# Weights' work of the first stage spread over its tiles, and unread TensorE products at stage starts, stage ends and in the roots' chains

## What was changed

`keep_clock(pe, n, out)` issues n products of the identity with 256 columns of `xT` into a PSUM bank whose content nobody reads. It is called with 5 at the end of `project0`, with 4 at the start and 4 at the end of each `mix`, and in `Roots.on_tensor` with 4 before and 4 after the wait for the square root. In `begin` the 17 one-column bias products, before all ahead of tile 20, come two per tile from tile 12; VectorE's six scalings come one per tile from tile 24 and its 17 bias additions four per tile from tile 30, before all ahead of tile 24; the centring products come from tile 40 instead of 32.

```diff
+    def keep_clock(self, pe, n, out):
+        for _ in range(n):
+            pe.matmul(out[:, 0:N], self.ident[:, :], self.xT[:, 0:N], start=True, stop=True)
...
-    AT_ZC, AT_BIAS, AT_SCALE, AT_CUTS, AT_CUTS_KEPT = 16, 20, 24, 32, 34
+    AT_ZC, AT_BIAS, AT_SCALE, AT_SHIFT, AT_CUTS, AT_CUTS_KEPT = 14, 12, 24, 30, 40, 42
...
             for t in range(NT):
-                if t == AT_BIAS:
-                    biases()
+                for n in range(max(2 * (t - AT_BIAS), 0), min(2 * (t - AT_BIAS) + 2, len(FOLDED))):
+                    bias(n)
+                if 2 * (t - AT_BIAS) == len(FOLDED) + 1:
+                    turn_zc()
...
-                if t == AT_SCALE:
-                    scale()
+                if AT_SCALE <= t < AT_SCALE + len(FOLDS):
+                    scale(t - AT_SCALE)
+                for n in range(max(4 * (t - AT_SHIFT), 0), min(4 * (t - AT_SHIFT) + 4, len(FOLDED))):
+                    shift(n)
+                if t == AT_SHIFT + 4:
+                    place()
...
# project0, TensorE, after its last product
+            pe.wait_ge(two, DUOS - 1)
+            core.keep_clock(pe, 5, bank[0])
...
# mix, TensorE, ahead of its first instruction and after its last
+            core.keep_clock(pe, 4, bank[7])
...
             product(channels - 1)
+            core.keep_clock(pe, 4, bank[7])
...
# Roots; called by finish and finish_out just ahead of first_factors
+    def on_tensor(self, pe):
+        self.core.keep_clock(pe, 4, self.core.bank[7])
+        pe.wait_ge(self.rooted, 1)
+        self.core.keep_clock(pe, 4, self.core.bank[7])
```

More of the change, by code:

```diff
@@ L322, in turn, with bias, turn_zc @@
                 mm.then_inc(turned, 1)
[L324 to L330, removed]
+            def bias(n):
+                if n == 0:
+                    pe.wait_ge(weights_in, 48)
+                name, _, shift = FOLDED[n]
+                rows = slice(0, C if name in STACKED else P)
+                pe.matmul(bank[BANKS][:, n:n + 1], w(name)[rows, :], col(shift)[rows, :], start=True,
+                          stop=True).then_inc(bias_mm, 1)
+            def turn_zc():
                 pe.wait_ge(zc_made, 1)
@@ L355, in _, with scale, shift, place @@
         def _(dve):
[L356 to L365, removed]
+            def scale(f):
+                names, _, factor, _, _ = FOLDS[f]
+                if f == 0:
+                    dve.wait_ge(bias_mm, len(FOLDED))
+                dve.tensor_scalar(columns(names), columns(names), col(factor), None, ALU.mult).then_inc(scaled, 1)
+            def shift(n):
+                b = FOLDED[n][1]
+                if b:
+                    made = dve.tensor_tensor(core.bias[:, n:n + 1], bank[BANKS][:, n:n + 1], col(b), ALU.add)
+                else:
+                    made = dve.tensor_copy(core.bias[:, n:n + 1], bank[BANKS][:, n:n + 1])
+                made.then_inc(bias_sb, 1)
+            def place():
                 dve.wait_ge(zc_mm, 1)
@@ L1474, in unit @@
                         gate_product(t, w("wg"), columns(t))
+            roots.on_tensor(pe)
             for made in roots.first_factors(pe, nq, FAC):
```

## What the kernel has to compute

```python
# layer 0; layers 1 to 3 have the same stages with other widths and masks
def _L0_conv_ref(x, ...):
    a = jax.nn.sigmoid((x @ Wa1 + ba1) * (x @ Wa2 + ba2))
    b = jax.nn.sigmoid((x @ Wb1 + bb1) * (x @ Wb2 + bb2))
    g = jax.nn.sigmoid(x @ Wg + bg)
    z = jnp.einsum('bikc,bkjc->bijc', a, b)
    return g * (_ln(z, ln2_g, ln2_b) @ Wz + bz)

x = x + _L0_conv_ref(_gn(x), ...)   # _gn: 32 groups of 2 channels
x = x + _L1_conv_ref(_gn(x), ...)
```

## Where the time went without the edit

| what | before |
|---|---|
| median of 3 runs | 1588.93 us (1588.11 to 1591.24) |
| profiled execution, its own time | 1591.19 us |
| span of the profiled execution | 1589.4 us |
| mean granted TensorE clock | 0.94 of full |
| busy share PE / DVE / ACT / POOL | 85% / 77% / 62% / 28% |
| last tile of the first stage on VectorE ends about | 65.8 us |

### One profiled run, no edit

The page is one execution under the profiler, slowest core; times in us unless marked ns, Lnnn a source line. Parts: engine busy times, 40 slices in busy tenths (PEclk is TensorE's granted clock), DMA queues, the critical chain, the costliest instruction groups (busy, mean ns, idle before and its releaser), DMA issues. The chain is left out here.

```text
span 1589.4 us, 26467 instructions
## 1 busy us (share of the span) xinstructions
PE 1357.7 (85%) x9025; PEld 750.7 (47%) x9025; DVE 1217.4 (77%) x2069; ACT 978.3 (62%) x1578; POOL 447.3 (28%) x387
## 2 busy tenths in 40 slices
PE   5767797878796997799979998898889979995987
PEld 5516332222583442345559997222245537772443
DVE  5644787699699886789957777997689968997664
ACT  4675588634344787677846665356768856662555
POOL 5400397320000893310000000685320000002665
PEclk9898898999898998999989999898999989996999
DMA  9368210056785220489988886794168989996998
GB/s 352 121 193 298 92 54 1 1 160 199 257 291 199 94 80 1 144 293 342 339 314 305 302 305 229 273 375 173 38 267 343 345 326 382 418 401 212 381 392 313
DMA packets 152692, 381.60 MB, mean 240 GB/s; under 512 B 15728, under 2 KB 15984, under 8 KB 152432
## 3 DMA queue, kind: packets, MB, share of 16 engines
q1 hardware_dynamic: 140176, 356.64, 61.8%
q10 hardware_dynamic: 12384, 23.28, 3.9%
HBM read 191.11 MB, written 188.74 MB: 239 GB/s over the span
## 5 line engine op out<-in xcount | busy, mean ns | idle before, releaser
L1162 PE MATMUL banks<-work 128*128 128x256 f32 x1408 | 335.5, 386 | 21.8 <-DVE work L1233 11.9
L1162 PEld LDWEIGHTS banks<-work 128*128 128x128 f32 x1408 | 262.3, 195 | 68.5 <-issue 16.7
L714 PE MATMUL banks<-work,w 64*64 64x512 f32 x2048 | 265.4, 609 | 12.5 <-DVE work L941 9.7
L1514 POOL TENSOR_TENSOR xT<-xT,work 128x512 f32<-128x512 f32 x192 | 241.0, 1271 | 60.0 <-DVE work L1563 56.6
L941 DVE SCALAR_TENSOR_TENSOR work<-banks,bias,work 128x512 f32<-128x512 f32 x256 | 188.5, 748 | 39.7 <-PE banks L714 33.0
L830 ACT ACTIVATE work<-banks,bias 128x512 f32<-128x512 f32 x256 | 171.7, 685 | 57.8 <-PE banks L714 57.7
L1192 ACT COPY work<-banks 128x512 f32<-128x512 f32 x176 | 103.1, 586 | 145.2 <-PE banks L1162 141.6
L714 PEld LDWEIGHTS banks<-work,w 64*64 64x64 f32 x2048 | 105.0, 135 | 129.7 <-DVE work L941 80.2
L1331 POOL MEMSET work<- 32x2048 bf16 x4 | 7.2, 1799 | 563.6 <-issue 466.7
L1259 DVE TENSOR_TENSOR work<-work 128x512 f32<-128x512 f32 x176 | 120.9, 687 | 58.3 <-ACT work L1192 57.2
L1563 DVE SCALAR_TENSOR_TENSOR work<-banks,bias,work 128x512 f32<-128x512 f32 x192 | 141.9, 747 | 30.2 <-ACT work L1488 15.1
(11 more groups left out here) (168 smaller groups left out, 2161.9 us busy)
## 6 DMA issues: line engine op xcount, KB each, us to landing
hidden_rows<-work SPq DMA_DIRECT2D x128, 512.0 KB, 4.0
work<-hidden_rows SPq DMA_DIRECT2D x120, 512.0 KB, 6.8
products<-work SPq DMA_DIRECT2D x88, 512.0 KB, 4.0
work<-products SPq DMA_DIRECT2D x88, 512.0 KB, 5.0
work<-gate_rows SPq DMA_DIRECT2D x64, 512.0 KB, 5.7
work<-hidden SPq DMA_DIRECT2D x40, 512.0 KB, 6.1
work<-in_x SPq DMA_DIRECT2D x32, 512.0 KB, 4.7
gate_rows<-work SPq DMA_DIRECT2D x32, 512.0 KB, 3.3
```

The source lines that it names most:

```text
L714: mm = pe.matmul(out[side, :], w(name)[rows, side], h[rows, t % H, :], start=True, stop=True)
L1162: mm = pe.matmul(ZB[c % 2][:, r * N:r * N + N], a[:, kk, rows_of(r, c)], x[:, kk, :], start=(kk == 0), stop=(kk == 1))
L1514: pool.tensor_tensor(columns(t), columns(t), term[:, t % RING, :], ALU.add).then_inc(x_sb, 1)
```

## Forecast, written ahead of the run

It took the first stage as bound by four nearly equal engines, and later places by TensorE's low clock after waits. 4 + 1.8 + 4.5 + 3.5 - 1 = 12.8 us off 1588.9, less some DMA loss, gave 1577.0 us, between 1569.5 and 1584.0.

## Timing with the edit

About level: a run takes 0.46% less time than it did.

| what | before | after |
|---|---|---|
| median | 1588.93 us (5 runs) | 1581.05 us (5 runs, 1579.79 to 1581.71) |
| ratio | | 0.9954, 95% interval 0.9942 to 0.9966 |
| profiled execution, own time / span | 1591.19 / 1589.4 us | 1581.19 / 1579.4 us |
| mean granted TensorE clock | 0.940 | 0.955 |

The account below looks back on a forecast made before the run.

Parts of the forecast that it names:

- the forecast 12 us: Whole kernel: the gain from 1588.9 to the predicted 1577 us, after some of the first stage's head start is lost to DMA.
- Spreading the first stage is worth 4 us of 7.5 us of holes: First stage: six banks and six buffers absorb the spread pieces, saving 4 of VectorE's 7.5 us of idle holes.
- 1.8 us in layer 0's finish and 1.5 us in each of the others: Finishes: unread products avoid TensorE's slow clock, saving 1.8 us in layer 0, 1.5 us each in the other three.
- the 6.3: Four finishes: the whole gain in us that the prediction expected there from unread products around the roots.
- 1.5 us in mix 0 and 2 us in mix 1, nothing in mixes 2 and 3: Mix starts: full clock saves 1.5 us and 2 us; in mixes 2 and 3 late loads let the clock fall again.
- The added products cost 1 us where they end last: Unread products: they fit into waits, with 1 us charged where they end last.
- 9.8 of the 12.8 us of the sum: Finishes and mix starts: unread products' gains of 1.8, 4.5 and 3.5 us, within a total of 12.8 us.

## Review

### Why the prediction was right on the direction and the range, and off in its sum

The kernel went from 1588.93 to 1581.05 us, 7.9 us less, inside the forecast range of 1569.5 to 1584.0 us but a third short of the forecast 12 us.

**The main cause is the first stage, and in it the placing of TensorE's 17 bias products.** In one block they take TensorE for 4.2 us (34 passes), VectorE waits 2.9 us for a tile, and TensorE then works on at a low clock (0.65 of full from 28 to 32 us). Two per tile, they leave pauses of 0.3 to 0.4 us and the clock stays at full speed. With the first stage's change and no unread products the kernel took 0.9964 of the time before (0.9945 to 0.9983), and the stage ended at 62.5 us in place of 66.8. With those bias products put back into one block, and all else of that kernel kept, the stage ended at 65.9 us and the kernel took 0.9999 of the time before (0.9979 to 1.0019). In the five traces with the block VectorE's hole behind it is 2.9 to 4.8 us; in the three without it none there is over 0.42 us. The block itself makes the hole: VectorE goes on 0.6 us after its end, and behind that its pauses are of 0.15 us, although the clock is low. The clock matters where it falls within the block: in the one trace in which it did, the block took 5.5 us in place of 4.2 and the hole was 4.8.

**"Spreading the first stage is worth 4 us of 7.5 us of holes": right in kind, and its size was met partly by chance.** The stage ended 4.7 us sooner. VectorE's holes shrank by 3.0 us of this (7.5 to 4.5), not by 4. Its first tile came 0.6 us sooner by the loads, and over eight traces that moment lies between 12.5 and 13.1 us whatever the kernel. The remaining 1.1 us lie in VectorE's own busy stretches, most of it in the scalings: the six took 3.8 us before, but also only 3.1 us when they stood in one block and just the bias products were spread, so it is not their spreading that shortened them, and why they were shorter is open. Of the holes that stay, 1.63 + 0.23 + 0.67 + 0.54 us lie at the centring products, which were to stay; the first and third of them follow waits of TensorE for ScalarE's copies. That spreading VectorE's work would help as well was assumed without a distinction, and no gain from it was found: with that work in one block and the bias products spread, the stage ended at 62.6 us. VectorE is what the stage runs on, and an engine that is the limit loses nothing by taking its own work at once, while a block on TensorE starves it.

**"1.8 us in layer 0's finish and 1.5 us in each of the others": this step failed.** It took for granted that unread products around the root would leave the clock at full speed for the real work. They hold it through the wait. But TensorE then rests 1.9 us until the first part of the reciprocal is there, makes factors in short pieces, and the clock falls just as the gate and output products begin (0.57 in the four us from 176). From the reciprocal to the third output tile the changed kernel was 1.2, 1.0 and 0.3 us faster than the trace of before in layers 0 to 2 and not at all in layer 3, 2.5 us of the 6.3. Against the mean of five traces without these products it is 1.5 us: layer 0's 1.2 is clear of their spread, layer 1's only just, and layer 2's lies within it. With only these products added the time was 1.0006 of before (0.9983 to 1.0030), and the same measure gained nothing against that mean. With eight products after the root in place of four, the rest was filled and the gain in that measure was 4.0 us against the mean, 5.0 against the one trace; the time, 0.9979 (0.9956 to 1.0003), does not settle that it reaches the end.

**"1.5 us in mix 0 and 2 us in mix 1, nothing in mixes 2 and 3": not borne out.** Mix 0 began 1.0 us slower in the changed kernel, its first product at the low clock (3.62 us); its 11.5 us lie within the 10.3 to 12.4 us of the seven other traces, so they decide nothing. Mix 1 was 3.7 us shorter from its start to its first sum, but that is not the products' doing alone: with only the products at the mixes' starts the same stretch took 14.6 us, longer than the 13.7 before, and the time was 0.9992 of before (0.9967 to 1.0016). They raise the clock, and the next wait for a load (1.8 us there) lets it fall. A kernel with no products at the mixes' starts needed 10.8 us in that stretch; in it the second load came without a wait and the first product ran at full speed. That mixes 2 and 3 gain nothing agrees with the changed kernel within 1 us, but does not test it: mix 2's start took 13.0 to 16.0 us in the seven other traces.

**"The added products cost 1 us where they end last": no such delay was found.** The mixes' last sums and the reciprocals follow as before in mixes 0 to 2. At the end of layer 0's projecting stage TensorE idles 8.0 us after them, and in the roots' chains it rests 1.9 us between them and the factors.

Three us here and there in one trace are no evidence in this kernel: in seven other traces, the one of before among them, the stretch from mix 1's start to its first sum took 10.8 to 14.6 us, and that of finish 0 and project 1 233.5 to 237.6 us, with changes that do not order them. So in the two traces 4.7 us are the first stage's and the rest is not assigned; the unread products may have a part in it. Nor is it shown that there is a rest: the first stage's change alone, at 0.9964 (0.9945 to 0.9983), is not told apart from the whole change at 0.9954.

That the time fell into the range owes something to luck. The unread products were to bring 9.8 of the 12.8 us of the sum, and these gains did not come as told. The first stage's 4 us alone would have given 1584.9 us, just outside the range.

### What to carry to other kernels

In a stream in which all engines need nearly the same time per tile, find the one that sets the pace, and place side work so that this engine never waits: small pieces on the engines that feed it. On that engine itself, a block cost no more here than pieces. To keep a clock up, look at the granted clock where the real work begins, not where the filler runs; filler that stopped 1.9 us short of the work was of little use here. Judge a stretch of a few us by several traces before putting it down to a change.

### What the runs showed of the hardware that was not expected

A block of one-column products kept TensorE busy, and yet the clock fell: in the kernel before, TensorE is busy for 4.00 of 4 us from 24 to 28 us, and the granted clock is 0.65 in the next four us, with no idle time between. The same holds in the four other traces with this block (0.50 to 0.68). The block goes at the pace of its weight loads, 34 in 4.22 us for 34 products in 4.20:

```profile
24.43 4.22 PEld L329 LDWEIGHTS banks<-vec,w 128*128 128x128 f32 x34
```

That is 124 ns from load to load. The Trainium skill, "TensorE: Matmul & The Clock Gate", section "LDWEIGHTS (loading the stationary operand)", puts a load's nanoseconds at its number of columns divided by 1.2. For these 128 columns that makes an estimate of 107 ns; the trace is above it. Between transposes the same passes cost less. In the kernel after, a tile with four of them starts every 0.84 us (at 19.28, 20.14 and 20.97), one without takes 0.46 us back to back (28 transposes in 3.22 us), so four cost about 0.38 us against 0.50 in the block.
